# A two-layer decoder block on eight cores: stacks filled by transfers, GpSimd's work in pieces, and products on ones at the start

### What is the reference?

```python
# layer 0
h = differential_attention(norm(x))       # 32 causal query heads of 8, 8 key heads, lambda coefficient, two projections
x = x + h
x = x + cross_attention(norm(x), ctx)     # 16 heads of 8, 512 keys, scores clipped at 1e4
x = x + binarised_ffn(norm(x))            # weights alpha * sign(w), 512 hidden
# layer 1
x = x + hyperbolic_attention(norm(x))     # log map, 16 heads, exp map
x = x + cross_attention(norm(x), ctx)
x = x + mlp(norm(x))
x = x + swiglu(norm(x))                   # int weights / 127, 384 hidden
```

### What was edited?

- The zeros and ones of the cross stacks `ks_c` and `qc`, which GpSimd wrote with memsets, are now four transfers on SyncE's queue from a zeroed and a one-filled tile; they stand behind the transfers of a0's values and ahead of the two loads of `chk`.
- GpSimd's split of the context keys, its signs of the FFN's weights, and its blanks of the value tiles are cut into pieces (256 columns, 16 blocks).
- The three parts of a0's second tile are made by GpSimd (`split_tile_1`) instead of VectorE and ScalarE. ScalarE copies the values out before it moves the batches.
- TensorE runs 18 products on a tile of ones before it waits for its first load. The context's values are projected behind a0's projection instead of ahead of its transposes.
- On VectorE the lambda coefficient moves from behind fill 3 to behind fill 13, and the key bound from behind fill 14 to behind a0's attention.

```diff
-WARM = dict(c0=8, a1=48, c1=28)
+WARM = dict(a0=18, c0=8, a1=48, c1=28)
+PIECE = 256
...
+            pe.wait_ge(ini["eps"], 4)
+            for _ in range(WARM["a0"]):
+                nc.tensor.matmul(bank(0), ones_b[:, 0:P], ones_b, start=True, stop=True)
             pe.wait_ge(ld["second"], 16 * 2)
-            project_ctx(0, 4)
+            project_ctx_keys(0, 4)
             pe.wait_ge(ld["a0"], 16)
             norm_pe("a0")
             project_a0()
+            project_ctx_values(0, 5)
...
# ScalarE, split_a0_act
                 high_a0(1, r)
-                batch_act(0, r)
-                replicate_a0(1, r, "k")
-                batch_act(2, r)
-                replicate_a0(1, r, "q")
-                batch_act(4, r)
...
+                else:
+                    nc.scalar.activation(rest["a0"][:, 1, :], bank(1)[:, 0:320], ACT.Copy).then_inc(split_a0["h"], 1)
+                    act.wait_ge(split_a0["low"], 1)
                 nc.scalar.activation(v_nat[:, :, :], ps[:, 0:TILES, 320:384], ACT.Copy).then_inc(split_a0["v_ev"], 1)
+                for b in BY_ACT:
+                    batch_act(b, r)
...
# VectorE
-                        if k == "a0" and r == 0 and i == 3:
+                        if k == "a0" and r == 0 and i == 13:
                             lambda_coef()
-                        if k == "a0" and r == 0 and i == 14:
-                            key_bound()
...
+            nc.vector.memset(hid[:, 0, :], ONES_BF16).then_inc(ini["eps"], 1)
...
             attention_dve("a0")
+            key_bound()
             tail_dve("a0")
...
# GpSimd
+            def split_tile_1():
+
+                J, x = split_a0, rest["a0"][:, 1, :]
+                pool.wait_ge(J["h"], 3)
+                for what in "kq":
+                    left, count = by_chunk(x, what), KVH if what == "k" else QH
+                    link(nc.gpsimd.tensor_tensor(left, left, slots(1, what, 0), ALU.subtract))
+                    o = slots(1, what, 1, dict(q=3, k=2)[what])
+                    link(nc.gpsimd.tensor_copy(o, by_chunk(x, what, 2)))
+                    o = slots(1, what, dict(q=3, k=2)[what], 2)
+                    link(nc.gpsimd.tensor_copy(o, slots(1, what, 0).unsqueeze(2).broadcast_to([P, count, 2, HD])))
+                    nc.gpsimd.tensor_tensor(slots(1, what, dict(q=2, k=5)[what]), left, slots(1, what, 1), ALU.subtract)\
+                        .then_inc(J["l1"], 1)
+                    pool.wait_ge(J["l1"], 1 if what == "k" else 2)
...
-            pool.wait_ge(split_a0["l"], 4)
+            split_tile_1()
             blank_values("c0")
+            pool.wait_ge(ld["weights"], 16 * 3)
             split_ctx(0, "c0")
-            key_ones("c0")
-            for x in (ks_c[64:P, :], qc[64:P, :], qc[32:64, :]):
-                signal(nc.gpsimd.memset(x.bitcast(F32), 0.0), "rows")
             blank_values("a1")
 
-            pool.wait_ge(ld["weights"], 16 * 3)
+            for n in range(0, 2 * FH1, PIECE):
+                w, t0, t1 = f1w[:, n:n + PIECE], bin_t[:, 0, n:n + PIECE], bin_t[:, 1, n:n + PIECE]
+                link(nc.gpsimd.tensor_scalar(t0, w, 0.0, None, ALU.is_gt))
+                link(nc.gpsimd.tensor_scalar(t1, w, 0.0, None, ALU.is_lt))
+                link(nc.gpsimd.tensor_tensor(t0, t1, t0, ALU.subtract))
+                ins = nc.gpsimd.tensor_tensor(t1, w, t0, ALU.mult)
...
# SyncE
             values_a0()
+            zero, one = ks_a0[64:P, :], ones_b[32:64, 0:512]
+            for dst, src, n in ((ks_c[64:P, :], zero, 2048), (qc[64:P, :], zero, 2048), (qc[32:64, :], zero[0:32], 2048),
+                                (ks_c[32:64, :], one, 512)):
+                dst = dst.rearrange("p (a n) -> p a n", n=n)
+                sp.dma_start(dst, src.unsqueeze(1).broadcast_to([src.shape[0], dst.shape[1], n])).then_inc(ini["rows"], 16)
             sp.dma_start(chk[:, 0:NX].rearrange("p (b n) -> p b n", b=B), x_all.rearrange("b (p j) d -> p b (j d)", j=TILES))\
                 .then_inc(ld["check"], 16)
```

More of the change, by code:

```diff
@@ L277, in build_program @@
         safe = sb("safe", [P, 1], I32)
+        ones_b = hid[:, 0, :].bitcast(BF16)
         o_own, x_gen = (hid[:, i, :].rearrange("p (t d) -> p t d", d=D) for i in range(2))
@@ L294, in build_program @@
         norm = {k: (norm_of[k], 0) for k in norm_of} | {k: (late_norm, i) for i, k in enumerate(("f1", "a1", "c1", "f2"))}
-        split_a0 = sems("split_a0", "mm h rep low l v_ev v_st")
+        split_a0 = sems("split_a0", "mm h rep low l l1 v_ev v_st")
         split_c0 = sems("split_c0", "mm h low l st")
@@ L365, in batch_tile, with highs_a0, reps_a0, lows_a0 @@
             return i if what == "k" else i // 2
+        def highs_a0(r):
+            return TILES * r + (1 if r else 0)
+        def reps_a0(r):
+            return 4 * r - 2 if r else 0
+        def lows_a0(r):
+            return 6 * r - 3 if r else 0
         def batch_move(b):
@@ L421, in batch_pe @@
                 what, i, part = BATCHES[b]
-                n = TILES * r + batch_tile(b)
-                pe.wait_ge(J["rep"], 2 * n + (1 if what == "k" else 2))
-                pe.wait_ge(J["l"], 2 * n + (1 if what == "k" else 2))
+                n = 1 if what == "k" else 2
+                if batch_tile(b) == 0:
+                    pe.wait_ge(J["rep"], reps_a0(r) + n)
+                    pe.wait_ge(J["l"], 2 * r + n)
+                else:
+                    pe.wait_ge(J["l1"], 2 * r + n)
+                    if r:
+                        pe.wait_ge(J["rep"], reps_a0(r) + 2 + n)
                 if b in (4, 5):
@@ L427, in batch_pe @@
                 if b in (8, 9):
-                    pe.wait_ge(J["rep"], 4 * (r + 1))
-                    pe.wait_ge(J["l"], 4 * (r + 1))
                     pe.wait_ge(J["v_ev"], r + 1)
@@ L443, in batch_pe, with project_ctx_keys, project_ctx_values @@
                 last.then_inc(A["tp"], 1)
-            def project_ctx(i, b):
+            def project_ctx_keys(i, b):
+                nc.tensor.matmul(bank(b), w_ctx[:, 2 * i * D:(2 * i + 1) * D], ctxT[:, :], start=True, stop=True)\
+                    .then_inc(split_ck["mm"], 1)
+            def project_ctx_values(i, b):
                 J = split_ck
-                nc.tensor.matmul(bank(b), w_ctx[:, 2 * i * D:(2 * i + 1) * D], ctxT[:, :], start=True, stop=True)\
-                    .then_inc(J["mm"], 1)
                 for kt in range(SC // P):
-                    last = nc.tensor.matmul(bank(b + 1)[:, kt * P:(kt + 1) * P], ctxT[:, kt * P:(kt + 1) * P],
+                    last = nc.tensor.matmul(bank(b)[:, kt * P:(kt + 1) * P], ctxT[:, kt * P:(kt + 1) * P],
                                             w_ctx[:, (2 * i + 1) * D:(2 * i + 2) * D], start=True, stop=True)
@@ L542, in attention_pe @@
                     pe.wait_ge(A["order_late"], 17 * r + 3)
-                    pe.wait_ge(ini["rows"], 1)
+                    pe.wait_ge(ini["keys"], 1)
                     pe.wait_ge(ini["zeros"], 1)
                     pe.wait_ge(ini["masks"], 2)
-                    pe.wait_ge(split_ck["h"], 2)
+                    pe.wait_ge(split_ck["h"], 1)
                 else:
@@ L554, in attention_pe @@
                             pe.wait_ge(A["order_late"], 17 * r + {6: 7, 12: 13, 18: 17}[i])
+                        if k == "a0" and i == 1:
+                            pe.wait_ge(split_ck["h"], 2)
                         if i >= 2:
@@ L755, in _ @@
             pe.wait_ge(ld["weights"], 16 * 3)
-            pe.wait_ge(ini["rows"], 4)
+            pe.wait_ge(ini["rows"], 16 * 4)
             project_query("c0")
@@ L775, in _ @@
             pe.wait_ge(att["a1"]["v_in"], 1)
-            project_ctx(1, 4)
+            project_ctx_keys(1, 4)
+            project_ctx_values(1, 5)
             keep_warm(6, WARM["a1"])
@@ L818, in high_a0 @@
                 act.wait_ge(J["mm"], TILES * r + j + 1)
-                act.wait_ge(ini["keys"], 1)
+                if j == 0:
+                    act.wait_ge(ini["keys"], 1)
                 nc.scalar.activation(nat[:, j, :, 0:HD], bank(j)[:, 0:320].rearrange("p (c d) -> p c d", d=HD), ACT.Copy)\
@@ L823, in replicate_a0 @@
             def replicate_a0(j, r, what):
-                act.wait_ge(split_a0["h"], TILES * r + j + 1)
+                act.wait_ge(split_a0["h"], highs_a0(r) + j + 1)
                 o = slots(j, what, dict(q=3, k=2)[what], 2)
@@ L838, in split_a0_act @@
                 high_a0(1, r)
-                batch_act(0, r)
-                replicate_a0(1, r, "k")
-                batch_act(2, r)
-                replicate_a0(1, r, "q")
-                batch_act(4, r)
                 if r:
+                    for what in "kq":
+                        replicate_a0(1, r, what)
                     act.wait_ge(split_a0["v_st"], 16 * r)
-                act.wait_ge(split_a0["low"], 6 * r + 4)
+                    act.wait_ge(split_a0["low"], lows_a0(r) + 4)
+                else:
```

(87 more changed lines are left out.)

### What did one profiled run look like?

One profiled execution on the slowest core, in us unless ns is written; L12 is line 12 of the kernel. 1 busy time (PEld: TensorE's weight loads), 2 busy tenths in 40 slices (PEclk: granted clock), 3 DMA queues, 4 the chain that ended last, 5 costly groups with the idle time before them and its releaser, 6 DMA issues.

```text
span 268.8 us, 3737 instructions; the slowest of 8 cores (264.2 to 268.8 us)
## 1 busy us (share of the span) xinstructions
PE 192.1 (71%) x1448; PEld 109.1 (41%) x1448; DVE 126.4 (47%) x331; ACT 118.3 (44%) x167; POOL 64.6 (24%) x82
## 2 busy tenths in 40 slices
PE   0789369898649699998356099659405789999655
PEld 0475246566338324443135065224202324443344
DVE  0365976973322697841132545001284087860122
ACT  8276124556430303777254363038443001778251
POOL 6009999401300641110063007012000001110000
PEclk9999859999966999999958759959955999999989
DMA  6501780001532100004000001826100400000000
GB/s 153 180 0 18 181 183 6 4 2 39 103 39 71 20 0 1 5 8 175 10 4 0 0 0 61 105 68 100 21 0 0 88 2 1 1 3 1 2 0 20
DMA packets 9001, 11.24 MB, mean 42 GB/s; under 512 B 3664, under 2 KB 6864, under 8 KB 8688
## 3 DMA queue, kind: packets, MB, share of 16 engines
q1 hardware_dynamic: 8352, 8.17, 13.2%
q0 software_dynamic: 480, 2.36, 5.0%
q10 hardware_dynamic: 144, 0.39, 0.6%
HBM read 9.05 MB, written 1.77 MB: 40 GB/s over the span
## 4 chain that ended last, share of the span: by engine, by line
PE 50%; DVE 24%; ACT 9%; DMA 9%; issue 5%; SPq 1%; DVEq 0%; ACTq 0%
PE ps L530 9%; PE ps L466 6%; PE ps L396 5%; PE ps L492 4%; DVE mx L1109 3%; ACT probs L890 3%; DMA qs<-parts_k_a 3%; DMA w_ctx_sb<-w_ctx 2%; PE ps L695 2%; PE ps L605 2%; PE ps L441 2%; PE ps L640 2%; DMA qc<-parts_q_c 2%; PE ps L500 2%; PE ps L646 2%
## 5 line engine op out<-in xcount | busy, mean ns | idle before, releaser
L890 ACT ACTIVATE probs<-ps 128x1024 f32<-128x1024 f32 (+1 forms) x48 | 45.5, 953 | 50.7 <-PE ps L492 39.0
L1109 DVE TENSOR_REDUCE mx<-ps 128x1 f32<-128x512 f32 x64 | 40.5, 683 | 15.3 <-PE ps L466 15.2
L396 PE MATMUL ps<-mask_qk,identb 128*128 128x512 bf16 x153 | 41.1, 390 | 0.1
L1125 DVE RECIPROCAL rden<-ps 128x8 f32<-128x8 f32 x20 | 4.1, 206 | 52.5 <-PE ps L605 52.5
L466 PE MATMUL ps<-ks_c,qc 128*128 128x512 bf16 x64 | 23.3, 385 | 5.7 <-issue 2.0
L404 PE MATMUL ps<-wa,xn 128*128 128x128 f32 x12 | 3.8, 418 | 26.3 <-DVE xn L1021 17.8
L396 PEld LDWEIGHTS ps<-mask_qk,identb 128*128 128x128 bf16 x153 | 15.3, 101 | 15.5 <-issue 1.9
L492 PE MATMUL ps<-qc,ks_c 128*128 128x256 bf16 x128 | 19.3, 274 | 0.1
L530 PE MATMUL ps<-probs,v_c 128*32 128x256 f32 x256 | 19.2, 389 | 0.0
L350 POOL CAST m_parts<-mx 128x8 bf16<-128x8 f32 x8 | 1.5, 189 | 70.3 <-DVE mx L1109 43.2
L890 ACT ACTIVATE probs<-ps,eps_col 128x1024 f32<-128x1024 f32 x8 | 8.6, 1112 | 15.2 <-PE ps L500 14.7
(11 more groups left out here) (244 smaller groups left out, 374.0 us busy)
## 6 DMA issues: line engine op xcount, KB each, us to landing
chk<-ctx_all SPq DMA_DIRECT2D x1, 1344.0 KB, 14.5
chk<-x_all SPq DMA_DIRECT2D x1, 1024.0 KB, 10.6
ks_c<-parts_k_c POOLq DMA_DIRECT2D x4, 256.0 KB, 5.2
parts_k_c<-parts_ck POOLq DMA_DIRECT2D x2, 384.0 KB, 3.6
f2w<-w_f SPq DMA_DIRECT2D x1, 576.0 KB, 4.9
f1w<-w_f SPq DMA_DIRECT2D x1, 512.0 KB, 7.0
ks_c<-parts_k_c POOLq DMA_DIRECT2D x4, 128.0 KB, 7.8
wa<-w_a ACTq DMA_DIRECT2D x1, 384.0 KB, 6.0
```

The costliest lines, as they stand in the source:

```text
L396: nc.tensor.matmul(bank(b), identb[:, :], mask_qk[:, :, :].rearrange("p a b -> p (a b)"), start=True, stop=True)
L890: nc.scalar.activation(o[:, :, 0:n], slot[:, :, 0:n], ACT.Exp, scale=SCALE, bias=eps_col[:, 2:3] if c.kind == "hyper" else 0.0).then_inc(A ...
L1109: return nc.vector.tensor_reduce(mx[:, f:f + 1], src, AX.X, ALU.max, negate=True)
```

### How fast was the old version?

| | us |
|---|---|
| time, median of 3 runs (lowest, highest) | 270.68 (269.78, 271.3) |
| the profiled execution: its time | 270.65 |
| the profiled execution: span of its slowest core | 268.8 |
| TensorE matmul, busy | 192.1 (71%) |
| VectorE, busy | 126.4 (47%) |
| ScalarE, busy | 118.3 (44%) |
| GpSimd, busy | 64.6 (24%) |

### What happened to the run time?

Slower: a run takes 2.0% more time than it did.

The changed kernel took 276.02 us (median of 4 runs, 274.84 to 276.88) against 270.23 (median of 4) for the kernel before: ratio 1.0204, 95% interval 1.016 to 1.0248. It is slower by 5.8 us. The profiled execution took 276.88 us; its slowest core spans 275.1 us (268.8 before).

A forecast was written before the change was run, and what follows sets the result against it. The prediction took the first attention as the bound: PE waiting for opening projections, small VectorE instructions and the first row of maxima on SyncE's queue. Gains of 1.5 and 2.2 us gave 270.7 - 3.7 = 267 us, range 257 to 273.

The forecast's parts named there:

- 1.5 us gained up to the first scores: First attention: 1.5 us gained by the start of the first scores, at 44.83 us before, despite the bulk.
- 2.2 us gained behind them: Behind the start of the first scores: 2.2 us gained from the key bound and smaller stalls.
- The opening: Opening projections: values moved behind, products on ones perhaps warming the clock; first score fill about 4 us earlier.
- pieces were to save some 4 us: Two tiny VectorE instructions, 3.36 and 2.23 us beside large GpSimd ones, fall to 0.7 us with 256-column pieces.
- 32 had been forecast: First attention: without transfers the first scores, at 44.83 us before, could start near 32 us.
- The queue was to keep its order: SyncE's queue: row of maxima waits behind fills and check loads, through at 43 to 47 us; most of 8 us given back.
- the fills' term: SyncE's queue: cross-stack fills, 2.36 MB ahead of the check loads, add 8 to 11 us at the check loads' pace.
- The clock was forecast to have cooled: From the first scores on: they come when they did before, on a cooled clock; no size given.
- The other branch: SyncE's queue: small transfers slip past the bulk, 8 to 12 us stay, time about 259; no separate chance given.
- Slower: Whole kernel, chance 0.25; strongest way: fills at two thirds of the loads' pace, row at 50 us, cold steps, about 273.

### Why was the prediction wrong?

The main cause of the slower time is the place of the fills, the four transfers that write the zeros and ones of the cross stacks. They put 2.36 MB on SyncE's queue ahead of the check loads (2.42 MB: 2368 KB of 1024 bytes; the prediction counted 2.37) and of the first row of maxima, and TensorE's first scores wait for that row: 18.6 us without a product, and first scores at 48.1 us where they had started at 44.8. With the zeros and ones written by GpSimd again and all else of the change kept the kernel took 263.9 us; with the fills alone added to the kernel before it took 280.9, against some 270.5 for the kernel before. So they cost 10 to 12 us, and the rest of the change is worth 6.8 us.

The prediction had this mechanism and summed it wrongly. It counted 1.5 us gained up to the first scores and 2.2 us gained behind them; measured were 3.3 us lost and 3.0 us lost.

Point by point:

- The opening was to start the first score fill about 4 us earlier. Right: 15.95 instead of 20.46 us.
- Large GpSimd instructions were to be what stretches tiny VectorE instructions, and pieces were to save some 4 us. Right in kind, but only in part by the pieces. The cast of 128x16 that took 2.23 us took 0.22, the second one 0.53 instead of 1.61: 3.1 us, with the long memsets gone from beside them as well. The lambda coefficient's three instructions, of which the copy took 3.36 us, had held up the row for 4.7 us; this went because they were moved, to 51 us, where GpSimd has nothing to do and the copy takes 0.17. The row of maxima was ready 13.5 us earlier, 4.5 of them from the opening, and TensorE stood ready for the first scores at 29.5 us; 32 had been forecast. The Trainium skill (SBUF — State Buffer, "Who interferes with whom") says that a GpSimd instruction and a VectorE cast or copy in a mode that uses the port pair shared with GpSimd exclude each other for a whole instruction, while a VectorE instruction with two inputs in SBUF is not held up by a GpSimd instruction that only writes. The trace of before agrees: beside GpSimd's memsets the two casts took 2.22 and 1.61 us, the subtraction between them 0.17.
- The queue was to keep its order, with the bulk through at 43 to 47 us, and the first scores a little earlier than before. The mechanism was right; the step that failed is the size of the fills' term, 8 to 11 us "at the check loads' pace". The bulk started 5.5 us earlier (20.78 against 26.28), about as forecast (5), but the last check load landed at 47.9 us instead of 41.3: the fills added 6.6 + 5.5 = 12.1 us, and the first scores came 3.3 us later than before instead of 1.5 us earlier. 12.1 is in fact the check loads' pace: at the 189 GB/s that they reached in the kernel before, 2.36 MB take 12.5 us (an estimate). The 1.5 us also took the early end of the prediction's own range: first scores at 43.3 us, with a bulk through at 43 to 47. SyncE issued the row 8.5 us after it was ready; that this cost anything beside the bulk is not shown, for with the zeros and ones on GpSimd the row was issued when it was ready and still landed with the end of the check loads (34.5 and 34.4 us).
- The clock was forecast to have cooled, but this got no term of its own in the sum: the second step that failed. From the first scores to the residual's addition 2.2 us were to be gained, by the key bound and smaller stalls; the kernel took 34.7 us instead of 31.75. Up to the end of the first products with the values it took 6.8 us instead of 3.8: until about 54 us the granted clock was 0.50, and a step's first score product took 0.21 us where it takes 0.11 later. From there to the last copy of such products out of PSUM it took 21.8 us instead of 22.8, so 1.0 us of the 2.2 can be seen (the key bound's two instructions now take 0.68 and 0.16 us, in time that VectorE would have waited). The end of the attention lost 0.9 us: the four products of its last projection went at 1.23 instead of 1.15 us, those of the one before at 1.23 instead of 0.73, at a granted clock of 0.50 to 0.55. Why the clock fell earlier there is open; in the traces of the four other variants the projection before the last took 0.73.
- Summed: 3.3 us from the late start and 3.0 us from the stretch behind it make the 6.2 us by which the addition is late, and nothing changes after it.
- The other branch, that a small transfer slips past the bulk, was offered for the time of 259. On one queue it did not slip at all (15.35 us from issue to landing). With the rows issued by ScalarE on its own queue the kernel took 269.5 us: the first row got ahead of the check loads, issued beside and after it, but not of the fills under way. Two such rows took 8.2 and 9.6 us for 12 KB, where an undisturbed row of 6 KB takes 2.0. The Trainium skill (DMA: Bandwidth & Descriptors, "Queues, rings and completion order") says that a queue is consumed in its order on each of the DMA engines, and that an engine takes turns between queues. The trace agrees on the first, as far as the row on SyncE's queue came in with the end of all that stood ahead of it (48.0 and 47.9 us); on the second, a separate queue bought only part of the wait, 6.5 of the 12 us that taking the fills away buys.
- "Slower" was put at 0.25, with 273 us for fills at two thirds of the loads' pace. The fills were not slow in this way: with the check loads issued behind the rows (264.8 us) they were through 14.9 us after the first was issued, the check loads of the kernel before in 15.0. For this branch the prediction had the row at 50 us and 273 in all; the row came at 48 and the time was 276, so that the work behind the wait was priced too low here too.

What stays open: whether the 8 to 10 us on a separate queue come from work that the DMA engines have already taken in or from the way they alternate. No run tells these apart. That small transfers are slow under this load is shown; why is not.

### What carries over to other kernels?

When an engine is freed by turning its memsets into transfers, look up what small transfer comes next on that queue and who waits for it: here a 12 KB row, ready at 24 us, decided 276 against 264. Price bulk ahead of a critical transfer to the bulk's very end, and give the half-speed work after the wait a term of its own. Making the work faster up to a transfer gains nothing beyond the time at which that transfer can land: with the fills alone added to the kernel before, the row was ready 6.8 us earlier and landed later. Loads that are not read for long after they land can go behind such a transfer: the check loads, read 39 us after they had landed, gained 11 us when they were issued behind the rows.

### What did the runs show of the hardware?

- Issuing behind pending bulk on the same queue holds the issuer. SyncE's issue of the first check load took 0.45 us in the kernel before and 2.65 us behind the fills; four large issues in a row took 2.5 to 2.65 us each, where the first two fills took 0.75 and 0.60. The row, ready at 24.2 us, was issued at 32.7.
- Products on ones at the start speed up the work behind them: with 18 of them (6.62 us) ahead, the two products of the context's keys took 0.86 us together, against 2.08 before. That this is the clock is read from durations: the longest of the 18 took 0.63 us and the shortest 0.38, as other products of this shape (128x512, bf16) did later in the same trace at granted clocks of 0.50 (at 52.2 us) and 1.00 (at 21.4 us). The clock row itself reads 1.00 in the opening of both kernels and does not show it.
- Fills from one part of SBUF to another moved at about the pace of loads from HBM: the changed kernel's stretches of 2 us from 22 to 32 us, with the fills at the head of the queue, show 174 to 184 GB/s, and the check loads of before averaged 189 GB/s over 28 to 41 us.
